# Two graph-attention layers on one core: order of products and transposes in a slot, place of the weight sums, added matmuls at both ends

### What is the reference?

```python
for layer in range(2):                     # x: (128, 64, 512); 16 heads of 32
    q, k, v = heads(x @ Wqkv + bqkv)       # Wqkv: (512, 1536)
    scores = einsum('bhnd,bhmd->bhnm', q, k) / sqrt(32)
    scores = where(adj + eye > 0, scores, finfo.min)
    y = einsum('bhnm,bhmd->bhnd', softmax(scores), v)
    x = layernorm(x + y @ Wproj + bproj)   # over the last axis, eps 1e-5
```

### What was edited?

S3 goes ahead of S2 in the slots that have a value tile, and the transposes come directly behind S2, with the first half of the values behind them. The sums of weight pairs 2 and 3 of the first layer go from VectorE in slots (0,2) and (0,3) to GpSimd in (1,0) and (1,1), and GpSimd now does its sums ahead of the inverse deviation of the same slot, in the second layer too; their splits, the load and sums of the mixed bias and its product (`MIX_SLOT`) come later. ScalarE splits T3 ahead of T2. TensorE gets 40 matmuls ahead of the first values, and 5, 4 and 3 matmuls around the last transposes, attention and projection; nothing reads what these write.

```diff
@@ -28,6 +28,7 @@
 ALL_PAIRS = 2 * LAYER_PAIRS
 LAST = 2 * STAGES - 1
 RING = 5
+WARM_TURNS = 40
 
 EPS = 1e-5
 MASKED = -3.0e38
@@ -72,7 +73,7 @@
     if plain(group - 1):
 
         return T2, T3, T1, T4, B11, B21, B12, B22
-    return B11, B21, T2, T3, T1, B22, T4, B12
+    return B11, B21, T3, T2, T1, B22, T4, B12
 
 
 X_COUNT = {}
@@ -111,7 +112,7 @@
 LATE_V = {(STAGES - 1, 0): (0, 1)}
 
 
-LATE = {(0, 0): (0, 0, SUMMED), (0, 1): (0, 1, SUMMED), (0, 2): (0, 2, SUMMED), (1, 0): (0, 3, SUMMED),
+LATE = {(0, 0): (0, 0, SUMMED), (0, 1): (0, 1, SUMMED), (1, 0): (0, 2, SUMMED), (1, 1): (0, 3, SUMMED),
         (STAGES - 2, 0): (1, 0, PLAIN), (STAGES - 2, 1): (1, 1, PLAIN),
         (STAGES - 1, 1): (1, 2, PLAIN),
         (STAGES, 2): (1, 0, SUMMED), (STAGES, 3): (1, 1, SUMMED),
@@ -120,11 +121,11 @@
 LAST_PLAIN = (STAGES - 1, 1), (1, 3, PLAIN)
 
 
-SUMS = {(STAGES + 1, 0): (1, 2), (STAGES + 1, 1): (1, 3)}
-DVE_SUMS_LAST = {(0, 2): (0, 2), (0, 3): (0, 3), (STAGES, 2): (1, 0)}
+SUMS = {(1, 0): (0, 2), (1, 1): (0, 3), (STAGES + 1, 0): (1, 2), (STAGES + 1, 1): (1, 3)}
+DVE_SUMS_LAST = {(STAGES, 2): (1, 0)}
 DVE_SUMS_WITHIN = {(STAGES, 3): (1, 1)}
 
-MIX_SLOT = (2, 1)
+MIX_SLOT = (3, 2)
 
 
 def transposed(k, p):
@@ -446,7 +447,7 @@
 
                         sp.wait_ge(w_lo_done, w_count(0, p - 2, S4))
                         load_pair(0, p)
-                    if (k, p) == (1, 2):
+                    if (k, p) == (1, 3):
 
                         sp.wait_ge(w_lo_done, w_count(0, 3, S4))
                         sp.dma_start(w_raw[:], proj_rows(1)).then_inc(mixed_raw_loaded, 16)
@@ -712,6 +713,9 @@
                 nc.tensor.matmul(bank, ones[:], proj_raw(layer)[:, 0, :], start=True, stop=True).then_inc(bias_mixed, 1)
 
             pe.wait_ge(consts_done, 6)
+
+            for _turn in range(WARM_TURNS):
+                nc.tensor.matmul(acc[:, 0, 0:P], ident[:], ident[:], start=True, stop=True)
             for half in range(2):
                 for v in range(PAIRS):
                     values(v, half)
@@ -754,10 +758,10 @@
                         attend(pair - 1, k)
                         plain_product(r, 1, 1, (1,))
                 elif within:
-                    for e in (A11, A12, S2, S3):
+                    for e in (A11, A12, S3, S2):
                         product(r, e)
+                    transpose_probs(pair - 1, k)
                     values(group + within[0], 0)
-                    transpose_probs(pair - 1, k)
                     if (k, p) == MIX_SLOT:
 
                         pe.wait_ge(side_done, chained(r) + 1)
@@ -785,8 +789,17 @@
                 for p in range(PAIRS):
                     slot(k, p)
 
+            def idle(count):
+
+                for _ in range(count):
+                    nc.tensor.matmul(acc[:, 2, :], x_hi[:, B11, 0, 0:P], wvp_hi[:, 0, 0:E], start=True, stop=True)
+
+            pe.wait_ge(v_saved, ALL_PAIRS)
+            idle(5)
             transpose_probs(ALL_PAIRS - 1, LAST + 1)
+            idle(4)
             attend(ALL_PAIRS - 1, LAST + 1)
+            idle(3)
             project(ALL_PAIRS - 1)
 
 
@@ -970,7 +983,7 @@
                     save_chain(r, 0)
                     split_next(p == 3, B11)
                     save_chain(r, 1)
-                    split_next(p == 3, B21, T2)
+                    split_next(p == 3, B21, T3, T2)
                 for half in LATE_V.get((k, p), ()):
                     split_v(1, half)
                 if pair > 0:
@@ -985,7 +998,6 @@
                 if pair > 0:
                     split_y(pair - 1, k)
                 if seven:
-                    split_next(p == 3, T3)
                     save_chain(r, 3)
                     split_next(p == 3, T1)
                 if eight:
@@ -1241,9 +1253,9 @@
                     split_pair(*LATE[k, p])
                 if transposed(k, p):
                     transpose_x(k + 2, transposed(k, p))
-                if (k, p) in ((1, 3), (2, 0)):
+                if (k, p) in ((2, 2), (2, 3)):
                     dve.wait_ge(mixed_raw_loaded, 16)
-                    mix_bias(1, (0, 1) if k == 1 else (2, 3))
+                    mix_bias(1, (0, 1) if p == 2 else (2, 3))
                 if pair > 0:
                     residual(pair - 1)
 
@@ -1340,10 +1352,10 @@
                         split_x(k + 2, ahead)
                     if p == 3:
                         split_x(k + 2, x_order(k + 2)[len(ahead):])
+                if (k, p) in SUMS:
+                    sum_pair(*SUMS[k, p])
                 if pair > 0:
                     inverse_deviation(pair - 1)
-                if (k, p) in SUMS:
-                    sum_pair(*SUMS[k, p])
 
             for k in range(2 * STAGES):
                 for p in range(PAIRS):
```

### What did one profiled run look like?

How to read it: one execution, slowest core, us unless ns; L and a number is a source line. 1 busy time by engine, 2 the same in 40 slices (tenths; PEclk the granted TensorE clock), 3 DMA queues, 4 the chain that set the end, 5 groups by cost and what they waited for, 6 DMA issues and landing times.

```text
span 1812.8 us, 58307 instructions
## 1 busy us (share of the span) xinstructions
PE 1765.6 (97%) x25572; PEld 1500.2 (83%) x25572; DVE 1517.4 (84%) x1981; ACT 887.9 (49%) x1689; POOL 825.8 (46%) x760
## 2 busy tenths in 40 slices
PE   7989999999999999999999799999999999999996
PEld 5778888888888888888778688888888888888885
DVE  5788888888888888888868788888888888888887
ACT  5544444455444455445445344544544544554532
POOL 2435544455544455543325345544445544545511
PEclk9999999999999999999999899999999999999999
DMA  9132222222122222123323122212222212222111
GB/s 221 37 83 60 62 64 65 60 67 65 36 67 66 60 66 65 35 66 92 94 71 95 48 60 60 66 37 65 67 65 60 64 38 66 66 66 60 43 49 42
DMA packets 124524, 118.63 MB, mean 65 GB/s; under 512 B 8816, under 2 KB 88688, under 8 KB 124272
## 3 DMA queue, kind: packets, MB, share of 16 engines
q1 hardware_dynamic: 123632, 113.85, 25.3%
q10 hardware_dynamic: 640, 1.05, 0.3%
HBM read 81.31 MB, written 33.55 MB: 63 GB/s over the span
## 4 chain that ended last, share of the span: by engine, by line
PE 94%; DVE 3%; issue 1%; ACT 1%; POOL 1%; DMA 0%; SPq 0%; POOLq 0%; DVEq 0%; ACTq 0%
PE acc L558 34%; PE acc L614 19%; PE acc L700 13%; PE acc L705 6%; PE att L659 6%; PE att L646 6%; PE att L676 5%; PE acc L587 5%; PE att L614 1%; ACT probsT L915 0%; DMA x_in<-in_x 0%; DVE probs L1105 0%; DVE x_res L1118 0%; DVE stats L1121 0%; DVE row_max L1090 0%
## 5 line engine op out<-in xcount | busy, mean ns | idle before, releaser
L558 PE MATMUL acc<-x_hi,wqk_hi 128*128 128x256 f32 x1568 | 486.4, 310 | 16.1 <-ACT partial L896 10.8
L558 PE MATMUL acc<-x_lo,wqk_hi 128*128 128x256 f32 x1568 | 443.7, 283 | 0.0
L558 PE MATMUL acc<-x_hi,wqk_lo 128*128 128x256 f32 x1568 | 442.4, 282 | 0.0
L1285 POOL TENSOR_TENSOR var_eps<-mean_var,epsilon 128x1 f32<-128x1 f32 x128 | 24.7, 193 | 863.6 <-DVE mean_var L1124 863.6
L896 ACT ACTIVATE partial<-acc,bias_qkv 128x256 f32<-128x256 f32 x336 | 159.0, 473 | 420.7 <-PE acc L558 420.7
L558 PEld LDWEIGHTS acc<-x_hi,wqk_hi 128*128 128x128 f32 x1568 | 297.1, 190 | 43.0 <-issue 17.2
L558 PEld LDWEIGHTS acc<-x_lo,wqk_hi 128*128 128x128 f32 x1568 | 298.1, 190 | 0.2 <-issue 0.2
L558 PEld LDWEIGHTS acc<-x_hi,wqk_lo 128*128 128x128 f32 x1568 | 296.6, 189 | 0.0
L915 ACT ACTIVATE probsT<-att 128x1024 f32<-128x1024 f32 x123 | 126.5, 1029 | 311.3 <-PE att L659 311.3
L1092 DVE TENSOR_TENSOR probs<-probs,row_max 128x1024 f32<-128x1024 f32 x128 | 204.7, 1599 | 4.4
L1098 DVE TENSOR_REDUCE row_sum<-probs 128x16 f32<-128x1024 f32 x128 | 156.1, 1219 | 61.9 <-ACT probs L921 61.6
(11 more groups left out here) (101 smaller groups left out, 3293.4 us busy)
## 6 DMA issues: line engine op xcount, KB each, us to landing
x_res<-in_x SPq DMA_DIRECT2D x64, 256.0 KB, 2.7
hidden<-x_res SPq DMA_DIRECT2D x64, 256.0 KB, 2.1
x_in<-hidden SPq DMA_DIRECT2D x64, 256.0 KB, 4.9
x_res<-hidden SPq DMA_DIRECT2D x64, 256.0 KB, 2.7
out<-x_res SPq DMA_DIRECT2D x64, 256.0 KB, 2.1
x_in<-in_x SPq DMA_DIRECT2D x60, 256.0 KB, 5.3
w_raw<-in_L_gnn_Wqkv SPq DMA_DIRECT2D x96, 64.0 KB, 2.0
w_raw<-in_L_gnn_Wqkv SPq DMA_DIRECT2D x16, 128.0 KB, 6.3
```

The costliest lines, as they stand in the source:

```text
L558: last = nc.tensor.matmul(bank, w[:, e, kk, P * j:P * (j + 1)], xs[:, e, kk, :], start=(e in (A11, A12, S3) and kk == 0 and i == 0), stop= ...
```

### How fast was the old version?

| what | before |
|---|---|
| time, median of 3 (lowest to highest) | 1813.85 us (1812.9 to 1815.21) |
| the profiled execution: time, span | 1814.64 us, 1812.8 us |
| TensorE (PE) matmuls busy | 1765.6 us, 97% |
| VectorE (DVE) busy | 1517.4 us, 84% |
| ScalarE (ACT) busy | 887.9 us, 49% |
| GpSimd (POOL) busy | 825.8 us, 46% |
| mean granted TensorE clock | 0.993 of full speed |
| granted clock from 100 to 120 us, PE busy | 0.83, 16.27 of 20 us |
| granted clock from 1800 us to the end, PE busy | 0.74, 5.45 of 13 us |
| first matmul starts | 11.56 us |
| distance of the first fourteen matmuls, then | 0.43 us, 0.23 us |
| GpSimd has the constants ready | about 2.2 us |

### Did it help?

Run time went down by 1.6%.

The kernel after takes 1785.53 us (median, 1783.6 to 1786.79 us) against 1813.38 us for the kernel before in the same runs: ratio 0.9844, 95% interval 0.9827 to 0.9861. The profiled span fell from 1812.8 us to 1783.5 us.

A forecast was written before the change was run, and what follows sets the result against it. TensorE, busy 97% of the span, was taken to bound the kernel, so only idle time and slow clock could be won. Terms 13.9 + 7 + 0.5 + 1 + 0.5 = 22.9 us gave 1791.0 us, range 1786.0 to 1798.0 us.

The forecast's parts named there:

- The step that failed: Slots with a value tile: swapping S3 and S2 and moving the transposes earlier keeps TensorE's work; forecast gain nothing.
- The stalls of the second layer: Slots (17,0) and (17,1): moving GpSimd's sums ahead of the deviation removes two 5.4 us waits for A11's copy; 13.9 us.
- The first layer: VectorE's sums delay the residual A12 needs, 5.3 us, and lower the clock; moved to GpSimd, they return about 7 us.
- The later mixing: First layer's mixed bias: doing the mixing later gives perhaps 0.5 us.
- The ends: Added matmuls: fillers at the end, half a chance of 1.9 us, so 1 us; 40 at the start, net 0.5 us.
- The feared loss: About 109 slots each wait 0.25 us for VectorE's masking before the earlier transposes: 27 us, ending at 1818 us; slower 0.02.

### Why was the prediction wrong?

The forecast was 1791.0 us, 1786.0 to 1798.0 us; measured were 1785.53 us. The direction was right, and so was the mechanism of the largest term; one step was wrong, and two terms were mis-sized.

**The step that failed: that the swap of S3 and S2, with the earlier transposes, keeps TensorE's work and so brings nothing.** The swap alone brought the kernel from 1815.7 us in the same runs to 1801.25 us, ratio 0.992 (0.9905 to 0.9934), 14.5 us; the transposes alone left it at 1815.65 us. Before, S2 followed A12 and needed ScalarE's copy of A11, which ended about 0.06 us after S2's weights could first have been loaded; in each ordinary slot this cost about 0.1 us, from 13.60 to 13.50 us. S3 in between gives the copy 0.72 us more. With the values put there instead, S2 still ahead of S3, the kernel took 1798.1 us and the slot 13.49 us, so it is the copy's time and nothing about the two products.

Why it was missed: the view of waits counted two waits of TensorE for that copy in the whole span, 5.4 us each, and none in the ordinary slots. At S2's start in slot (20,1) the recorded end of A12's last matmul lay beyond the start of the next (1183.10 against 1182.94 us), so no idle time was left to be counted. The Trainium skill, Perfetto Trace Analysis, Tensor Engine Instruction, says that the profiler estimates a TensorE instruction's end rather than observing it; the trace agrees, with the 0.16 us of overlap just named. That TensorE was busy 97% was then read as if only its idle time and its slow clock could be won. The pitch of matmul starts, 0.12 us within a product and 0.22 us at S2's first, was the sign to follow.

**The stalls of the second layer: mechanism right, size off.** The prediction put 13.9 us on two stalls in which ScalarE stood behind GpSimd's weight sums, and these behind the inverse deviation of the slot's end. With the sums put ahead of the deviation and nothing else the kernel took 1803.99 us, 11.7 us less (ratio 0.9936). The stalls went in full: the slots (17,1) and (17,2), of 20.67 and 20.58 us, became ordinary up to their last product, A22. But in the kernel after the slots (17,0), (17,1) and (17,2) are 1.1, 0.3 and 2.9 us over 13.51 us, together 4.2 us, nearly all of it in front of A22, which now comes after VectorE's late addition. In the first two GpSimd's weight sums run beside VectorE's splits (3.6 and 2.5 us for four splits, where they took 1.4 us in the kernel before). In the third GpSimd's subtractions on activations do (3.6 us); there the splits were slow before as well, 4.7 us, but the stall covered them. So 10.2 us are left of 13.9 us.

**The first layer: 7.5 us forecast, 5.8 us by the slots of the kernel after, the swap's share in them included, 5.0 us alone (ratio 0.9974).** VectorE's sums did hold up A12, and the slot (1,0) went from 19.53 to 13.51 us. The term took the new place as free: the last splits now fall into slot (1,2) beside GpSimd's subtractions, and this slot grew from 13.67 to 17.29 us. A22 waits 2.0 us there, and behind the wait the granted clock is 0.68 from 139.4 to 144.7 us, so that eight projection matmuls take 3.04 us instead of 1.87 us. The term also read the whole wait of 5.3 us for the residual as the sums': only its piece of 3.7 us was, and the other two, 1.3 and 0.2 us in slots (2,0) and (2,1), stood behind the mixing of the bias. The later mixing, forecast at 0.5 us, gave 3.4 us in its old slots and took 1.5 us in its new one and 0.6 us in (3,0), where A12 now waits for the residual behind it; with the moves of the first layer alone it gave 3.1 us and took 3.1 us.

**The ends: 1.5 us forecast, 1.5 us measured with the added matmuls alone, ratio 0.9989 (0.998 to 0.9998), so anything from 0.4 to 3.6 us.** At the end the eight projection matmuls took 1.92 us instead of 3.48 us, and the granted clock stayed at 1.00 through them, where it had been 0.74 from 1800 us. That cannot be charged to the fillers in full: without them the last slot came out anywhere between 7.1 and 10.6 us, and with them twice at 7.09 us. At the start, TensorE began its values 1.7 us later and did them at 0.23 us each; it reached the next products at 24.6 us, inside the 24.3 to 25.6 us of kernels without the 40 matmuls. A gain there is not shown.

**The feared loss did not come.** The prediction's way to a slower kernel was that the earlier transposes wait for VectorE's masking in each slot. In slot (20,1) of the kernel after the masking ended 0.75 us before they started, and so it is in most slots; only in (17,2), where VectorE was late, did they start 0.2 us later than usual, right behind the masking.

So the main causes of the measured 27.85 us are two of about equal size: a wait of a tenth of a microsecond in some hundred slots (10.3 us of the span) and the two stalls behind GpSimd's order (10.2 us), followed by the first layer's sums and mixing (5.8 us, with the swap's share in those slots). That the forecast came as near as it did is in part luck: the 10.3 us that it had at nothing stand against 3.7 us too much on the stalls and 1.7 us too much on the first layer.

### What carries over to other kernels?

An engine at 97% busy by modelled ends can still wait in every round: compare the start-to-start pitch inside a group of matmuls with the pitch where a semaphore ends, multiply by the rounds, and test it with an edit that gives the awaited engine more time. Between a product and the one that needs its copy, put any work that needs nothing: here one product of 0.72 us was a tenth of a microsecond short, two were enough. In a queue that runs in order, put work that is ready ahead of work that waits for the end of the slot, and then ask which wait stood behind the stall and which engine the moved work now runs beside.

### What did the runs show of the hardware?

- VectorE's subtractions with two operands in SBUF were slower beside GpSimd's: the one on 1024 columns took 2.07 us instead of 1.22 us beside a GpSimd subtraction of 2.16 us, and four splits 3.6 us instead of 1.4 us. The Trainium skill, SBUF — State Buffer, "SBUF: two separate sides", has VectorE operations with two SBUF inputs and GpSimd operations that read SBUF exclude each other on a shared port pair, one blocking until the other is done; the durations agree with one operation waiting for another, though the trace does not show the lock itself.
- The fall of the clock around TensorE's last pauses was not the same from one kernel to the next with the same tail. The last three pauses were 1.6, 1.2 and 0.7 us in all of them, but behind the last pause the granted clock was 0.64 over the projection of the kernel before, 0.52 with the transposes moved alone (nearly all of it at 1.2 GHz, the lower of the two levels) and 1.00 with the values between A12 and S2, and the last slot took 8.62, 10.61 and 7.10 us.
- At the start the first fourteen matmuls of the kernel before came 0.43 us apart and the later ones 0.23 us, while the granted clock in the windows of that stretch reads 1.00: the slow start is to be read from the matmuls' pitch, not from that column.
